# Six extra matmuls of constants ahead of the transposes of four layers, in a four-layer-type transformer chain on eight cores

### What does this kernel compute?

```python
def _layernorm(x, g, b):
    m = x.mean(-1, keepdims=True)
    v = ((x - m) ** 2).mean(-1, keepdims=True)
    return (x - m) / jnp.sqrt(v + 1e-05) * g + b
...
# block 0: self attention, cross attention, mixture of 8 experts
x = _layernorm(x + _attn(x, x, x, sa_wq, ..., True), ln1_g, ln1_b)
x = _layernorm(x + _attn(x, encoder_output, encoder_output, ca_wq, ..., False), ln2_g, ln2_b)
x = _layernorm(x + _moe(x, router_w, router_b, e_w1, e_b1, e_w2, e_b2), ln3_g, ln3_b)
# block 1: quantised self attention, quantised cross attention, gated feed-forward
...
# block 2: one wide causal attention
...
# block 3
h = _ln(x, ln1_g, ln1_b)
qkv = _lin(h, attn_qkv_w, attn_qkv_b)
q, k, v = jnp.split(qkv, 3, axis=-1)
a = _attend(_heads(q), _heads(k), _heads(v), causal=True)
x = x + _lin(a, attn_proj_w, attn_proj_b)
h = _ln(x, ln2_g, ln2_b)
q = _heads(_lin(h, q_w, q_b))
k = _heads(_lin(enc_out, k_w, k_b))
v = _heads(_lin(enc_out, v_w, v_b))
a = _attend(q, k, v, causal=False)
x = x + _lin(a, ca_proj_w, ca_proj_b)
h = _ln(x, ln3_g, ln3_b)
h = jax.nn.gelu(_lin(h, fc_w, fc_b), approximate=False)
x = x + _lin(h, proj_w, proj_b)
```

### What does the change do?

Ahead of the wait for `xn` of the first transpose, in four layers, TensorE issues six matmuls of 448 columns in bf16 (`ident16` by `causal16`) into `TP[0]`. They wait for no semaphore, nobody reads their result, and the next transposed softmax rows overwrite it.

```diff
@@ constants
 NRING = 4
 NP = 5
+BEATS = 6
 NT = 3
@@ TensorE, steps "trx" and "ctr"
                         if kind == "ctr":
                             pe.wait_ge(s["ctok_normed"], 1)
                         elif L.pre:
+                            if a[0] == 0 and L in (L0CA, L3SA, L3CA, L3FF):
+
+                                for i in range(BEATS):
+                                    pe.matmul(TP[0][0:T, 0:4 * T], ident16[0:T, 0:T], causal16[:], start=True, stop=True)
                             pe.wait_ge(s["xn_done"], plan.normed["ln", L.name] + 1)
                         else:
                             wait_x(pe, L)
```

### What does the profiler show before the change?

One profiled execution on the slowest core, in us unless ns is written; L12 is line 12 of the kernel. 1 busy time (PEld: TensorE's weight loads), 2 busy tenths in 40 slices (PEclk: granted clock), 3 DMA queues, 4 the chain that ended last, 5 costly groups with the idle time before them and its releaser, 6 DMA issues.

```text
span 292.2 us, 5195 instructions; the slowest of 8 cores (290.0 to 292.2 us)
## 1 busy us (share of the span) xinstructions
PE 237.2 (81%) x1770; PEld 198.0 (68%) x1770; DVE 180.4 (62%) x469; ACT 139.2 (48%) x405; POOL 27.3 (9%) x68
## 2 busy tenths in 40 slices
PE   2997689759999999974584998998966976799486
PEld 1765468539999999753462886787954754579375
DVE  2465589666778667577668983424563664599510
ACT  2381179425444454367514992435460280378411
POOL 0002100020000000012113440101001001000000
PEclk9997799856999999997576555799999797599859
DMA  6999999772399999994000000000000000000000
GB/s 138 260 242 335 295 332 309 262 208 85 128 276 259 293 331 317 301 305 168 2 0 1 1 1 2 1 2 0 0 2 0 2 1 0 0 3 2 0 0 18
DMA packets 23033, 35.67 MB, mean 122 GB/s; under 512 B 1960, under 2 KB 19568, under 8 KB 22384
## 3 DMA queue, kind: packets, MB, share of 16 engines
q1 hardware_dynamic: 23008, 35.35, 40.4%
HBM read 35.23 MB, written 0.11 MB: 121 GB/s over the span
## 4 chain that ended last, share of the span: by engine, by line
PE 55%; DVE 14%; ACT 13%; issue 11%; POOL 2%; DMA 2%; SPq 1%; DVEq 0%; ACTq 0%; POOLq 0%
PE ring L759 11%; PE ring L600 9%; ACT P L875 8%; PE attn_out L770 7%; PE turned L682 5%; PE ring L738 4%; PE ring L659 4%; PE attn_out L745 3%; ACT P L885 2%; PE attn_out L718 2%; ACT P_turned L896 2%; DVE P_turned L1196 2%; PE ring L667 2%; DMA attn_w<-in_L_xattn_sa_wq_dram 2%; DVE negm L1169 2%
## 5 line engine op out<-in xcount | busy, mean ns | idle before, releaser
L682 PE MATMUL turned<-ident,P 112*125 112x112 f32 (+1 forms) x208 | 41.9, 324 | 5.7 <-ACT P L885 2.8
L682 PEld LDWEIGHTS turned<-ident,P 112*125 112x125 f32 (+1 forms) x208 | 33.2, 207 | 15.6 <-DVE P_turned L1196 5.6
L875 ACT ACTIVATE P<-ring,negm 112x112 f32<-112x112 f32 (+1 forms) x80 | 34.8, 449 | 17.4 <-DVE negm L1169 16.7
L1169 DVE TENSOR_REDUCE negm<-ring 112x1 f32<-112x375 f32 (+1 forms) x44 | 24.5, 560 | 11.2 <-PE ring L667 5.6
L1196 DVE TENSOR_TENSOR P_turned<-turned,P_turned 125x336 f16<-125x336 f32 (+1 forms) x44 | 23.4, 532 | 7.4 <-ACT P_turned L896 7.4
L659 PE MATMUL ring<-keys_context_plain,keys_self 128*112 128x375 f16 x96 | 23.9, 369 | 3.9 <-DVE keys_self L1115 3.5
L759 PEld LDWEIGHTS ring<-hT,late_w 128*128 128x128 f32 x192 | 26.0, 210 | 0.2
L759 PE MATMUL ring<-hT,late_w 128*128 128x112 f32 x192 | 25.7, 292 | 0.0
L976 POOL TENSOR_TENSOR nrm<-nrm,neghalf 112x1 f32<-112x1 f32 x11 | 6.3, 569 | 198.9 <-DVE nrm L1041 198.9
L896 ACT ACTIVATE P_turned<-turned 125x336 f16<-125x336 f32 (+1 forms) x44 | 21.1, 479 | 2.4 <-PE turned L682 2.1
L875 ACT ACTIVATE P<-ring,negm,dmul 112x112 f32<-112x112 f32 (+1 forms) x32 | 17.6, 561 | 7.0 <-POOL negm L984 7.0
(11 more groups left out here) (182 smaller groups left out, 481.2 us busy)
## 6 DMA issues: line engine op xcount, KB each, us to landing
late_w<-in_L_xattn_e_w_dram SPq DMA_DIRECT2D x12, 1024.0 KB, 12.2
ff_w<-in_L_xattn_e_w_dram SPq DMA_DIRECT2D x2, 1024.0 KB, 15.9
attn_w<-in_L_xattn_e_w_dram SPq DMA_DIRECT2D x2, 1024.0 KB, 7.2
late_w<-in_L_xattn_wkv_dram SPq DMA_DIRECT2D x1, 2048.0 KB, 10.9
ff_w<-in_L_xattn_ff_w_dram SPq DMA_DIRECT2D x1, 2048.0 KB, 11.0
rows<-in_rows_dram SPq DMA_DIRECT2D x1, 1680.0 KB, 14.5
ff_w<-in_L_xattn_ff_w_dram SPq DMA_DIRECT2D x1, 1024.0 KB, 14.8
attn_w<-in_L_xattn_wq_dram SPq DMA_DIRECT2D x1, 1024.0 KB, 11.4
```

The source lines that it names most:

```text
L682: last = pe.transpose(TP[j % 2][0:w, i * T:(i + 1) * T], P[0:T, j % NP, i * w:(i + 1) * w], ident[0:T, 0:T])
L875: last = act.activation(P[0:T, j % NP, cs], frm[0:T, cs], ACT.Exp, bias=negm[:, j % 4, i:i + 1], scale=scale, accum_out=sums[:, parity(L), ...
L1169: dve.tensor_reduce(negm[:, j % 4, 0:L.per], src, AX.X, ALU.max, negate=True).then_inc(s["max_done"], 1)
```

### How fast was the old version?

| what | value |
|---|---|
| time, median of 3 runs | 294.22 us (293.99 to 294.51) |
| profiled execution: its own time | 294.05 us |
| profiled execution: span of the slowest core (6) | 292.2 us |
| spans of the 8 cores | 290.0 to 292.2 us |
| mean granted TensorE clock of the cores | 0.841 to 0.864 |
| TensorE (PE) busy | 237.2 us, 81% of the span, 1770 matmuls |
| VectorE (DVE) busy | 180.4 us, 62% |
| ScalarE (ACT) busy | 139.2 us, 48% |
| the chain that ended last | PE 55%, DVE 14%, ACT 13%, issue 11% |

### What happened to the run time?

Run time stayed within half a per cent, down by 0.33%.

| what | before | after |
|---|---|---|
| time, median over 22 runs each | 294.49 us | 293.82 us |
| ratio of after to before, 95% interval | | 0.9967 (0.9953 to 0.998) |
| profiled execution: time / span of the slowest core | 294.05 / 292.2 us | 293.8 / 292.0 us |
| profiled execution: spans of the 8 cores | 290.0 to 292.2 us | 286.3 to 292.0 us |
| mean granted clock of the cores | 0.841 to 0.864 | 0.858 to 0.881 |

By the ratio the kernel got 0.33% faster, about 0.97 us of 294.49. The forecast was 291.7 us. Direction and range held; the size didn't, as the gain is well under half of the 2.5 us forecast from 294.22.

The account below looks back on a forecast made before the run. TensorE at the lower clock was taken as the bound after three of four gaps. Terms -2.0 - 1.0 - 0.7 + 0.6 gave -3.1 us, of which the slowest core keeps 0.6: 291.7 us, range 289.4 to 294.6.

Parts of the forecast that it names:

- Without the change, TensorE works at the lower clock after three of the gaps and sets the pace there: Gaps at VectorE's normalisation: TensorE idles, then is the bound; in the last feed-forward 26 matmuls take 6.41 us at clock 0.50.
- Six matmuls cost 1.2 us at the upper clock and 2.3 us at the lower: In each gap: a 448-column matmul lets the next start 0.20 us later at the upper clock; six take 1.2 or 2.3 us.
- Last feed-forward: -2.0 us: Gap of 2.55 us holds all six; full clock afterwards saves at least 2.2 us, counted as 2.0 for a partial return.
- Last cross attention: -1.0 us: 5.0 us of TensorE work lies at clock 0.50, part waiting for masking on VectorE; 1.0 us counted as gain.
- Third self attention: -0.7 us: 1.69 us of idle is enough for six matmuls at the upper clock; about 0.7 us should come back.
- First cross attention: +0.6 us: No idle before the transposes: the six push the path by 1.2 us, perhaps half returned by a later full-clock stretch.
- The slowest core gains 0.6 us less than the sum: Across eight cores clock changes fall at different moments, so the slowest should keep 0.6 us of the 3.1 us gain.
- The strongest way to the other side, about 297 us: Clock not kept up; late six cost 2.3 us in first cross attention, 0.6 in third self attention; chance of slower 0.15.

### Why was the prediction too large?

The forecast was a gain of 2.5 us, to 291.7 us: 3.1 us from the four places together, less 0.6 us for the slowest of eight cores. The measured gain was 0.97 us by the ratio (0.67 us between the medians, 294.49 and 293.82 us). Summed over the stages around the four places, in one profiled execution of each kernel, the mean core gained 1.70 us instead of 3.1: the last feed-forward brought 0.76 us for 2.0, the third self attention 0.12 us for 0.7, the last cross attention 1.02 us for 1.0, and the first cross attention cost 0.20 us for 0.6. Below, the six are the six matmuls ahead of a layer's transposes, a low stretch is time at the lower clock, and the clock falls where the granted clock goes from 1.0 to 0.5.

**The main cause.** The six matmuls of the last cross attention take away what the six of the last feed-forward would bring. Before the change, the last feed-forward's start lay in a stretch of 10.2 us at the lower clock on all 8 cores. With the six in that layer alone the stretch shrank to 3.4 us on 4 of 8 cores and to 6.8 us on 2, the last stage (from that layer's transposes to the end) went from 13.74 to 11.85 us on the mean core, and over the timed runs the mean core's span fell by 1.39 us. With all four places the stretch shrank on 1 of 8 cores. With the third self attention and the last cross attention alone the mean core fell by 1.18 us, and with the last feed-forward added by 1.28 us: there these six brought 0.1 us, with a standard error of 0.2 us.

The traces say how. Over the kernels that had the six in both layers, 15 of 16 cores kept the full 10.2 us; with the feed-forward's and without the cross attention's it was 5 of 16. On all 32 cores with the six in the cross attention the clock fell 4.03 us or more ahead of the last transposes; the feed-forward's six shortened the stretch to 3.4 us on the 8 cores where that time was 3.74 to 4.03 us, and on no other. Averaged over the kernels, the last stage took 13.5 us with neither, 13.1 with the cross attention's six, 12.0 with the feed-forward's, and again 13.1 us with both. So beside the cross attention's six the feed-forward's add nothing that can be measured. The fall moved because the clock rose earlier around the last cross attention: counted from its transposes, the next fall came at 28.2 to 29.7 us without the six there (31 of 32 cores) and at 25.4 to 27.5 us with them. Why it falls that long after a rise stays open.

By the time alone the point is not shown: with the third self attention and the last feed-forward the ratio was 0.9966 (0.9949 to 0.9983), with all four 0.9967 (0.9953 to 0.998). What shows it are the core means and the lengths of the stretch, one profiled execution of 8 cores for each kernel. Both kernels with the six in the two layers have them in the third self attention too; the two layers alone were not run. But with the six in the last cross attention only, the clock fell 4.54 to 5.21 us ahead on all 8 cores, so the shift doesn't need the third self attention's.

**The slowest of eight cores.** The gain depends on the moment at which each core's clock changes, which differs from core to core. In the profiled execution after the change the cores ended between 286.3 and 292.0 us, before between 290.0 and 292.2 us, and the spread of the eight within a run grew from a standard deviation of 0.8 to 0.9 us to one of 1.5 us. But this was in the forecast, and about right. In five kernels with the six in one, two or three of the places the mean core gained 0.4 to 0.7 us more than the time did (in the sixth, the first cross attention alone, the time gained as much as the mean core or a little more), and the forecast had set aside 0.6 us. It is the sum that was too large. The Trainium skill, "TensorE: Matmul & The Clock Gate", section "Part 1: The HAM clock gate", says that the activity monitor behind the clock runs freely and doesn't restart with a kernel, so that one and the same kernel meets it at different points. The trace agrees: in the kernel before, the stretch that covers the last feed-forward began 2.76 to 4.25 us ahead of its transposes on the eight cores, and a low stretch behind the third self attention's transposes was on 7 of 8 cores in one execution and on 2 of 8 in another whose program was the same up to there.

Point by point:

- *Without the change, TensorE works at the lower clock after three of the gaps and sets the pace there.* Right in the main. In the third self attention 12 products took 2.59 us before and 1.69 us after, on the slowest cores. But that layer's low stretch is not there in every execution: it was on 20 of 32 cores over the four kernels without the six in it.
- *Six matmuls cost 1.2 us at the upper clock and 2.3 us at the lower.* Right: groups of six took 1.30 us and 2.40 to 2.45 us, pipeline tail included.
- *Last feed-forward: -2.0 us.* This is the step that failed. The last stage fell by 0.76 us on the mean core, and that was one core with 2.9 us and seven with 0.3 to 0.6 us. Without the six in this layer, but with those of the last cross attention, that stage was as short (12.93 and 13.30 us, against 12.98). The prediction took the four places as independent terms; alone, this one does shorten the stage by 1.9 us. With the others beside it, it brings nothing over them.
- *Last cross attention: -1.0 us.* The stage behind its transposes fell by 1.02 us on the mean core, which is the number forecast. But the term left out a cost, and put it at nothing without a reason: the gap here was 1.29 us on the slowest core before, and six matmuls at the lower clock take 2.4 us. They ended 0.3 to 1.5 us after `xn` on the eight cores after the change (on the slowest core the transposes came about 1.3 us late), and they cost the last feed-forward its gain. Alone this place brought the mean core 0.61 us and moved the time by a ratio of 0.9992 (0.9977 to 1.0007), which is no measurable gain.
- *Third self attention: -0.7 us.* The mechanism held: the low stretch behind it was on none of the 32 cores with the six in this layer, and the products behind it gave 0.9 us. The size is not settled. The stage from its transposes to the next ones, which holds the cross attention's late six as well, shrank by 0.12 us; without the cross attention's six it was 19.27 us, 0.81 us shorter than before. But two executions of the same program up to there, without any six matmuls, already differed by 0.64 us in that stage.
- *First cross attention: +0.6 us.* Too dark. The push was 1.23 us on the mean core and 1.03 us came back at once, as a low stretch about 33 us into the span was left on 4 cores instead of 7. Alone this place made the kernel slightly faster (ratio 0.9984, 0.9971 to 0.9997), and taking it out of the change left the mean core where it was, at 289.66 us for 289.65.
- *The slowest core gains 0.6 us less than the sum.* About right, as said above.
- *The strongest way to the other side, about 297 us.* It needed six matmuls late at the lower clock and no clock given back. The first half happened in the last cross attention, but the clock did come back elsewhere.

### What carries over to other kernels?

Filler work that keeps TensorE's clock up is worth what it does on the worst core: look at the spans and the granted clock of all cores, not at one trace, before summing. A gain on some of the cores reaches the slowest only in part: 1.39 us on the mean core was 0.5 to 0.65 us in the time. Terms for several places need not add, because one can shift when the clock falls ahead of the next; measure each place alone and in pairs, and drop those that gain nothing beside the others. Filler that outlasts its gap at the lower clock (six 448-column matmuls: 2.4 us) delays the very work that it should help.

### What did the runs show of the hardware?

- Around the last feed-forward the stretch at the lower clock was 3.4, 6.8 or 10.2 us long and nothing between, on 64 cores. With the six there alone, 0.2 us of difference in when the clock fell went with 3.4 or 10.2 us: a core where it fell 4.00 us ahead of the transposes had 3.4 us, one with 4.22 us had 10.2 us, in one and the same execution.
- A stretch could stay low although PE was busy nearly all through it. On the slowest core before, PE was busy for 6.41 of 6.80 us at clock 0.50 in the last feed-forward (278.7 to 285.5 us), and for 6.80 of 6.80 us at clock 0.50 from 162.75 to 169.56 us; there the clock was back only at 186.6 us.
- 1.2 us of matmuls without any use, on the path, made a kernel no slower: in the first cross attention the next stage became 1.03 us shorter, and with the six there alone the ratio was 0.9984.
